# Reordering the engines' work where attention gives way to the experts

**Profiler page.** The page is one execution under the profiler, slowest core; times in us unless marked ns, Lnnn a source line. Parts: engine busy times, 40 slices in busy tenths (PEclk is TensorE's granted clock), DMA queues, the critical chain, the costliest instruction groups (busy, mean ns, idle before and its releaser), DMA issues. The chain is left out here.

```text
span 368.7 us, 9030 instructions
## 1 busy us (share of the span) xinstructions
PE 335.7 (91%) x2558; PEld 315.3 (85%) x2558; DVE 288.2 (78%) x905; ACT 223.6 (61%) x529; POOL 221.0 (60%) x305
## 2 busy tenths in 40 slices
PE   7999899999999989968799999999999999999750
PEld 3889799999999779867799999999999999999650
DVE  4664578888889878785888888988988988888950
ACT  4573544444443366855588688688787778878600
POOL 2183103222222348669897787787888888876751
PEclk9899999999999999999999999999999999999965
DMA  8999944333332164865557557656656756755121
GB/s 258 329 349 349 422 176 134 119 118 120 120 121 73 41 212 112 250 140 160 163 151 231 163 153 244 172 150 228 181 155 208 202 156 190 220 159 142 17 29 14
DMA packets 31811, 63.88 MB, mean 173 GB/s; under 512 B 3566, under 2 KB 21948, under 8 KB 31660
## 3 DMA queue, kind: packets, MB, share of 16 engines
q1 hardware_dynamic: 24300, 54.90, 45.5%
q0 software_dynamic: 6416, 7.66, 10.8%
q10 hardware_dynamic: 1072, 1.05, 0.9%
HBM read 55.72 MB, written 7.88 MB: 173 GB/s over the span
## 5 line engine op out<-in xcount | busy, mean ns | idle before, releaser
L664 PE MATMUL psum<-xT_slot,w_now 128*128 128x128 f32 x928 | 110.8, 278 | 4.2 <-ACT xT_slot L1256 2.1
L664 PEld LDWEIGHTS psum<-xT_slot,w_now 128*128 128x128 f32 x928 | 105.8, 192 | 9.0 <-issue 5.5
L1265 ACT ACTIVATE hT_sb<-psum,b1T 128x128 f32<-128x128 f32 x232 | 65.7, 365 | 47.2 <-PE psum L664 20.3
L1357 POOL TENSOR_TENSOR rstd<-var,minus_half 128x1 f32<-128x1 f32 x40 | 54.8, 1370 | 19.6 <-DVE var L889 13.7
L1365 POOL DMA_INDIRECT slots<-ent,slot_i x22 | 23.9, 1084 | 53.2 <-DVE ent L930 42.6
L1401 POOL DMA_INDIRECT out<-y_out,row_now x29 | 48.9, 1686 | 6.5 <-issue 6.2
L1389 POOL TENSOR_TENSOR xb_slot<-x_slot,norm_sb 128x256 f32 (+1 forms) x29 | 45.6, 1572 | 3.0 <-PE psum L642 3.0
L673 PE MATMUL psum<-w_hi_even,h_hi_even 128*128 128x256 f32 x120 | 36.3, 302 | 5.6 <-DVE h_lo_even L1053 5.6
L1044 DVE TENSOR_TENSOR w_lo_even<-w_sb,w_hi_even 128x1024 fp32r<-128x1024 f32 x30 | 36.5, 1219 | 0.8 <-issue 0.8
L1044 DVE TENSOR_TENSOR w_lo_odd<-w_sb,w_hi_odd 128x1024 fp32r<-128x1024 f32 x28 | 35.9, 1284 | 0.7 <-issue 0.7
L1032 DVE SCALAR_TENSOR_TENSOR y_mid<-y_mid,rstd,norm_sb 128x256 f32<-128x256 f32 x29 | 21.3, 735 | 19.1 <-POOL rstd L1357 19.1
(11 more groups left out here) (187 smaller groups left out, 834.8 us busy)
## 6 DMA issues: line engine op xcount, KB each, us to landing
w_now<-w SPq DMA_DIRECT2D x29, 1024.0 KB, 5.1
w_sb<-w SPq DMA_DIRECT2D x8, 1024.0 KB, 11.7
adj_sb<-adj SPq DMA_DIRECT2D x10, 677.0 KB, 4.1
norm_sb<-norm_rows SPq DMA_DIRECT2D x1, 3072.0 KB, 16.6
out<-x_res SPq DMA_DIRECT2D x11, 128.0 KB
xf_rows<-xf_now SPq DMA_DIRECT2D x11, 128.0 KB
xf_early<-xf_now SPq DMA_DIRECT2D x7, 128.0 KB, 1.8
x_res<-x SPq DMA_DIRECT2D x3, 256.0 KB, 5.3
```

What stands on the lines that cost most here:

```text
L664: m = pe.matmul(psum[:, 2 * u + b, f * P:(f + 1) * P], w1_now[:, u, c, at:at + P], xT_slot[:, u, c, :], start=(c == 0), stop=(c == DC - 1))
L1265: m = act.activation(hT_sb[:, c * P:(c + 1) * P], psum[:, 2 * u + b, f * P:(f + 1) * P], ACT.Relu, bias=bias[:, c:c + 1])
L1357: pool.tensor_tensor(rstd2[:], var2[:], minus_half[:, 0:1], ALU.pow).then_inc(done, 1)
```

**Old kernel.**

- time, median of 3 runs (lowest to highest): 368.03 us (367.95 to 371.01)
- the profiled execution's own time, its span: 370.51 us, 368.7 us
- busy PE, DVE, ACT, POOL: 91%, 78%, 61%, 60% of the span
- granted PE clock, 40 to 345 us: 1.00
- PE busy, 100 to 120 us: 20.00 of 20 us
- PE busy, 120 to 140 us: 17.28 of 20 us
- PE busy, 140 to 190 us: 42.70 of 50 us
- PE busy, 200 to 220 us: 19.52 of 20 us

**Task.**

```python
def reference(x, adj, ...):
    x = x + gnn(_layernorm(x), adj, adj, Wq, bq, Wk, bk, Wv, bv)
    return x + ffn(_layernorm(x), router_w, w1, b1, w2, b2, gamma, beta)

def gnn(x, s, e, ...):
    q, k, v = x @ Wq.T + bq, x @ Wk.T + bk, x @ Wv.T + bv
    return softmax(q @ k.T / 16 + s + e) @ v

def ffn(x, ...):
    gate_vals, idx = top_k(x @ router_w, 2)
    gates = softmax(gate_vals)
    for e in range(8):
        h = relu(x @ w1[e] + b1[e]) @ w2[e] + b2[e]        # 256 -> 1024 -> 256
        w = sum(where(idx == e, gates, 0))
        out += w[:, None] * layernorm(x + h, gamma[e], beta[e])
    return out
```

**Change tried.** The seam's order is redone on all five engines. Nothing that is computed changes. TensorE turns the first table inside the scores of the last tile and the last tile's probabilities ahead of the low part of the tile before, and sums the last tile in another bank. VectorE finds the last maxima ahead of low parts; the list of units is cut into `count_blocks`, `find_columns` and `list_units`, which stand in different places. SyncE's store of a tile is cut in two. ScalarE and GpSimd get new orders for the first units.

```diff
@@ SyncE: store_tile is cut into store_rows (waits x1_ready) and store_normed (waits xf_ready) @@
-            store_tile(T - 3)
             sp.wait_ge(experts_ready, 1)
             sp.wait_ge(q_ready, T)
+            load_w1(0, 0)
+            store_rows(T - 3)
+            store_normed(T - 3)
             sp.wait_ge(s_done, SB * T)
-            load_w1(0, 0)
             load_w1(1, 1)
...
                 load_w1(i, i % 2)
                 if i == 2:
-                    store_tile(T - 1)
+                    store_rows(T - 1)
+                if i == 3:
+                    store_normed(T - 1)
@@ TensorE @@
-            def scores(t):
+            def scores(t, with_table=False):
                 pe.wait_ge(q_ready, t + 1)
                 for b, (k0, kn) in enumerate(KEY_BANKS):
+                    if with_table and b == SB - 1:
+                        pe.wait_ge(rank_taken, t - 2)
+                        turn_table(0)
...
+            for t in range(EARLY_TILES, T - 1):
                 turn_probs(t)
+                scores(t + 1, with_table=(t == T - 2))
                 pe.wait_ge(x1_ready, t)
                 weigh_high(t)
+                pe.wait_ge(rank_taken, t - 1)
+                if t == T - 2:
+                    pe.wait_ge(slots_ready, 1)
+                rank_tile(t - 1, count=(t == EARLY_TILES))
+                if t == T - 2:
+                    turn_probs(T - 1, lows_open=True)
                 weigh_low(t)
+            weigh_high(T - 1, bank=2)
+            for u in range(2):
+                pe.wait_ge(x_gathered[u], 16)
...
+            weigh_low(T - 1, bank=2)
+            pe.wait_ge(rank_taken, T - 2)
+            rank_tile(T - 2)
...
+            pe.wait_ge(xT_ready, 2)
             layer1(0, 0)
             pe.wait_ge(rank_taken, T - 1)
             rank_tile(T - 1, count=True)
+            pe.wait_ge(x1_ready, T)
             layer1(1, 1)
...
             layer2(2, 0)
+            pe.wait_ge(rank_taken, T)
+            turn_table(1)
             layer1(4, 0)
             turn_x(5, 1)
-            pe.wait_ge(rank_taken, T)
-            turn_table(1)
@@ VectorE, tiles 1 to 8, then tile 9 by itself @@
                 find_slots(t - 1)
+                if t == EARLY_TILES + 1:
+                    find_columns(0)
+                    list_units(0)
                 find_gates(t - 1)
                 if t == EARLY_TILES:
-                    list_units(0)
+                    count_blocks(0)
+            add_attention(T - 3)
+            take_sum(T - 2)
+            invert_sum(T - 2)
+            take_scores(T - 1, (T - 1) % 2, with_table=True)
+            find_members(T - 3)
+            take_lows(T - 2)
+            norm_x(T - 3)
+            find_slots(T - 3)
+            find_gates(T - 3)
@@ VectorE, last tile and first units @@
-            find_gates(T - 2)
+            dve.wait_ge(pv_done, T - 1)
+            take_lows(T - 1)
+            add_attention(T - 2)
+            take_sum(T - 1)
+            invert_sum(T - 1)
+            find_members(T - 2)
...
             split_w2(0, 0, e, 0)
+            norm_x(T - 2)
+            find_slots(T - 2)
+            add_attention(T - 1, bank=2)
+            find_members(T - 1)
+            find_gates(T - 2)
             split_w2(0, 0, e, 1)
-            add_attention(T - 1)
-            find_members(T - 1)
-            split_w2(1, 1, e, 0)
+            norm_x(T - 1)
             split_h(0, 0, 0)
-            split_w2(1, 1, e, 1)
+            find_slots(T - 1)
+            split_w2(1, 1, e_next, 0)
             split_h(0, 0, 1)
-            find_slots(T - 1)
-            norm_x(T - 1)
+            find_gates(T - 1)
+            split_w2(1, 1, e_next, 1)
             split_h(1, 1, 0)
-            find_gates(T - 1)
+            count_blocks(1)
             split_h(1, 1, 1)
+            find_columns(1)
+            step(2, 0, first=True)
             list_units(1)
-            step(2, 0, first=True)
             step(3, 1, first=True)
@@ ScalarE: unit 1's weight split and the gate of tile 9 go behind both take_xT @@
             take_xT(0, bank=0)
+            take_xT(1, bank=1)
+            split_w2(1, 1, expert_of(1))
+            exp_gap(T - 2)
@@ GpSimd @@
+            store_slots(T - 4)
+            store_slots(T - 3)
+            rsqrt(T - 2, moments2_ready, rstd2_ready)
+            pool.wait_ge(norm_loaded, 16)
+            add_bias(0, 0)
+            gather(2, 0, xf_early)
             add_bias(1, 1)
+            rsqrt(T - 1, moments2_ready, rstd2_ready)
             gather(3, 1, xf_early)
             store_slots(T - 2)
             store_slots(T - 1)
-            rsqrt(0, y_moments, y_rstd)
             add_bias(2, 0)
             gather(4, 0, xf_early)
+            rsqrt(0, y_moments, y_rstd)
+            read_table(1, T)
+            add_bias(3, 1)
             pool.wait_ge(x1_stored, 16 * (T + 1))
             add_rows(0, 0, True)
-            add_bias(3, 1)
+            rsqrt(1, y_moments, y_rstd)
             gather(5, 1, xf_early)
-            rsqrt(1, y_moments, y_rstd)
-            read_table(1, T)
+            add_bias(4, 0)
             add_rows(1, 1)
-            add_bias(4, 0)
```

More of the change, by code:

```diff
@@ L388, in _, with store_rows @@
                 .then_inc(table_ready, 16)
-            def store_tile(t):
+            def store_rows(t):
                 rows = TAIL if t == T - 1 else P
@@ L396, in store_tile, with store_normed @@
                     sp.dma_start(out[N:N + P, :], x_res[:, 0, :]).then_inc(x1_stored, 16)
+            def store_normed(t):
+                rows = TAIL if t == T - 1 else P
                 sp.wait_ge(xf_ready, t + 1)
@@ L420, in _ @@
                 if t > 0:
-                    store_tile(t - 1)
-            store_tile(T - 3)
+                    store_rows(t - 1)
+                    store_normed(t - 1)
             sp.wait_ge(experts_ready, 1)
             sp.wait_ge(q_ready, T)
+            load_w1(0, 0)
+            store_rows(T - 3)
+            store_normed(T - 3)
             sp.wait_ge(s_done, SB * T)
-            load_w1(0, 0)
             load_w1(1, 1)
-            store_tile(T - 2)
+            store_rows(T - 2)
+            store_normed(T - 2)
             for i in range(2, EARLY + 1):
@@ L550, in scores, with turn_probs @@
                     m.then_inc(s_done, 1)
-            def turn_probs(t):
+            def turn_probs(t, lows_open=False):
                 for j in range(T):
                     if j % CHUNKS_PER_BANK == 0:
+                        if lows_open:
+                            pe.wait_ge(pT_lo_ready, PT_BANKS * (t - 1) + j // CHUNKS_PER_BANK + 1)
                         pe.wait_ge(p_ready, SB * t + j // CHUNKS_PER_BANK + 1)
@@ L560, in turn_probs, with weigh @@
                 m.then_inc(pT_done, 1)
-            def weigh(p, v, b, first=False, last=False):
+            def weigh(p, v, b, bank, first=False, last=False):
                 m = None
@@ L565, in weigh, with weigh_high, weigh_low @@
                     rows = min(P, N - j * P)
-                    m = pe.matmul(psum[:, 6, 0:D + E], p[0:rows, j, :], v[0:rows, j, 0:D + E],
+                    m = pe.matmul(psum[:, bank, 0:D + E], p[0:rows, j, :], v[0:rows, j, 0:D + E],
                                   start=(first and j == 0), stop=(last and j == T - 1))
                 return m
-            def weigh_high(t):
+            def weigh_high(t, bank=6):
                 for b in range(PT_BANKS):
                     pe.wait_ge(pT_hi_ready, PT_BANKS * t + b + 1)
-                    weigh(pT_hi, v_hi, b, first=True)
-                    weigh(pT_hi, v_lo, b)
-            def weigh_low(t):
+                    weigh(pT_hi, v_hi, b, bank, first=True)
+                    weigh(pT_hi, v_lo, b, bank)
+            def weigh_low(t, bank=6):
                 for b in range(PT_BANKS):
                     pe.wait_ge(pT_lo_ready, PT_BANKS * t + b + 1)
-                    m = weigh(pT_lo, v_hi, b, last=True)
+                    m = weigh(pT_lo, v_hi, b, bank, last=True)
                 m.then_inc(pv_done, 1)
@@ L625, in _ @@
                 weigh_low(t)
-            for t in range(EARLY_TILES, T):
+            assert T == EARLY_TILES + 4
+            for t in range(EARLY_TILES, T - 1):
                 turn_probs(t)
-                if t + 1 < T:
-                    scores(t + 1)
+                scores(t + 1, with_table=(t == T - 2))
                 pe.wait_ge(x1_ready, t)
-                if t == EARLY_TILES + 2:
-                    pe.wait_ge(rank_taken, t - 1)
-                    turn_table(0)
                 weigh_high(t)
[L635 to L643, removed]
-                weigh_low(t)
-                if t == EARLY_TILES + 2:
-                    pe.wait_ge(slots_ready, 1)
-                    rank_tile(t - 1)
+                pe.wait_ge(rank_taken, t - 1)
[4 more added lines that the diff above has]
+                    turn_probs(T - 1, lows_open=True)
+                weigh_low(t)
```

(106 more changed lines are left out.)

**Effect.** Change in run time: -1.1%.

The changed kernel took 364.66 us (median of 6 runs, 363.99 to 365.57) beside 368.39 us for the kernel before (6 runs, 366.69 to 371.01). The ratio is 0.9887, with a 95% interval from 0.985 to 0.9924: about 1.1% faster, 3.7 us by the medians.

A forecast was written before the change was run, and what follows sets the result against it. TensorE was taken to bound the kernel, gains coming only from its seam waits: 6.5 us of gains less a 1.5 us charge gave 5.0 us, from 368.0 to 363.0 us, with 8 chances in 10 between 359.8 and 367.6 us.

The forecast's parts named there:

- The bound: TensorE bounds the kernel before and after, working 39.20 of 40 us deep in the units; gains come only from its seam waits.
- Weights of unit 3: In the seam, these weights no longer stand behind the store of the last normed tile; a 1.1 us wait goes nearly whole.
- Gather of unit 4: In the seam, this gather goes ahead of the experts' first rsqrt; most of a 1.8 us wait goes.
- Second table: In the seam, the second table read goes ahead of the row additions; a 1.7 us wait goes nearly whole.
- First gathers: In the seam, the first table's slots precede the last score bank's maximum, so these leave earlier; 1.1 us goes nearly whole.
- first unit list: In the seam, two thirds of this list leave the chain of the next tile's maxima; 0.8 us goes nearly whole.
- Charge for VectorE and GpSimd: 1.5 us lost: two tiles' slots, gates and norms precede unit 0's second low part; GpSimd's longer list can hold an rsqrt.
- The way to a slower kernel: The table's transpose, ahead of the last score bank, waits for a late read: 4 us beyond losing every gain, 372 us.

**Why the prediction came out as it did.**

The prediction was 363.0 us from 368.0, a gain of 5.0 us, with a range of 359.8 to 367.6 us. Measured were 364.66 us and 3.7 us. The way and the range were right, the size was a third too large. That the sum came so near is in part luck: its terms missed in both directions.

The main cause of the outcome: PE, which sets the pace of the whole kernel, stands still for less time between the last tiles and unit 5, because the last tiles' work and the first units' work on VectorE and GpSimd were reordered together. Its waits there came to 10.1 us before (118 to 196 us) and come to 6.7 us after (116.5 to 194.5 us, the same stretch counted from tile 8's product of high values and low probabilities). In the traces the change brings the units 3.65 us forward, and it takes both halves. With only the attention half of the change kept (the orders of the first expert units put back), the kernel took 369.01 us, ratio 0.9996, and 0.76 us were left in the trace at unit 8; with only the first units' orders kept, 367.18 us, ratio 0.9942, and 1.01 us. At a like mean clock, 0.980 to 0.982, the kernel before took 367.50 and 368.15 us, each half 366.61 us or more, both halves 364.33 to 364.90 us. The attention half alone brought layer 1 of unit 3 2.94 us forward and lost it at one place: GpSimd waited 5.78 us for unit 0's variance ahead of unit 4's gather, and PE 4.75 us for the rows. Moving that gather (with one bias ahead of it) before the wait brought the same kernel to 366.26 us, ratio 0.9927, 2.32 us in the trace. The whole change gains 1.3 us more than that in the traces; no run shows by itself which step these are.

- The bound was right. PE worked 39.20 us in 40 deep in the units before and 39.18 after, and what was won in the seam arrived at the end: 3.65 us at unit 8, 3.60 us at the last layer 2.
- Weights of unit 3, 1.1 us: they came whole (1.26 us between layer 2 of unit 1 and layer 1 of unit 3), but the reason given was only one of two. In the kernel with the attention half alone, which has the store of the last normed tile ahead of the weights again, the wait was gone as well. There the store itself goes sooner (142.21 us, 149.54 us before).
- Gather of unit 4, 1.8 us "nearly whole": half came. Layer 2 of unit 2 won 0.92 us on layer 1 of unit 3, because PE then waits 0.93 us for low parts at the same place. And the place of the gather was worth 1.6 us with the attention half alone, where unit 0's variance is late. With that gather and its bias alone put back behind unit 0's rsqrt in the changed kernel, the kernel took 365.61 us, ratio 0.9891, and the trace shows no loss at unit 8.
- Second table, 1.7 us: this is the term that failed whole. The wait for the table went, but from the start of layer 2 of unit 2 to that of layer 2 of unit 3, the stretch that holds the table's transpose in both kernels, nothing was won (8.92 us before, 9.09 us after). Unit 5's gather, 1.07 us, and low parts, 0.36 us, took its place. The prediction took each wait that goes for time won at the end ("each moves the end"); other waits stood close behind this one.
- First gathers and first unit list, 1.1 + 0.8 us: more came, 3.81 us at layer 1 of unit 0. The wait of 0.78 us for the last tile's high parts, left out of the sum, was among it: the three waits ahead of that start came to 2.67 us, and the other 1.1 us lies in the work around them, which went faster without them (most at the transposes of the last but one tile's probabilities, 1.12 us to the next start instead of 1.56). With the maxima put back behind the low parts, that start was 2.17 us later and the kernel took 365.89 us, ratio 0.9937.
- Charge for VectorE and GpSimd, 1.5 us for work that comes to stand ahead of unit 0's low part: too small, though put at the right place. Of the 3.81 us, 1.68 us reached layer 2 of unit 0, which needs a low part from VectorE, so 2.1 us were lost there. Most of that shows as the new wait of 1.7 us for the last members. With the last tile's rank moved behind layer 1 of unit 1, that wait was gone, layer 2 of unit 0 started 0.23 us sooner and the time was the same, 365.21 us: the low parts, not the rank, set that start. The waits for low parts in the seam came to 3.5 us together, 2.6 before. The list ahead of that low part was misread, too: the slots, gates and norm of tile 9 stood ahead of it before as well (136.73 to 138.48 us). New there are the last tile's norm and slots alone, some 1.1 us, about as much as the half split of 1.21 us that left.
- The way to a slower kernel, a late table inside the scores, did not come about: the first table's transpose stood at 123.78 us with no wait named ahead of it.

The terms came to 6.5 us and the charge to 1.5; at unit 8 the traces show 3.65. What is missing lies in the second table and unit 4's gather: of 3.5 us, 0.75 came (0.92 - 0.17). The first gathers, the list and the charge, 0.4 us together in the prediction, came to 1.68 us, and the weights to 1.26 instead of 1.1; they made up for part of it.

**What to carry to other kernels.**

A wait in the profile says who came last, not what comes next when that one is mended. At a seam, follow the second engine's list to its own time of arrival before a wait is booked as a gain; here a wait of 1.7 us for a table went and nothing was won. Two reorders that give little each may be worth trying together, where one makes work early and the other takes away the place at which it would wait: 0.76 and 1.01 us alone, 3.65 together. And align two traces at a matmul ahead of the change before their spans are compared: 2.5 of the 6.1 us between these two spans lay outside the seam.

**What the runs showed of the hardware.**

With the attention half of the change alone, PE waited 4.75 us for unit 4's rows. After that wait the clock granted to PE was the lower of its two levels (about 0.5 of 2.4 GHz) for some 3 us, and each matmul of layer 2 took 0.41 us instead of 0.28. Windows of that kernel, columns as in the earlier trace rows:

```profile
160.00:163.00 3.00, 0.00 (x0) 0.00 (x0) 2.89 (x9) 2.13 (x7) 2.76 (x4) 1.00 0.75 249
163.00:166.00 3.00, 2.53 (x12) 2.53 (x13) 1.43 (x1) 1.58 (x5) 2.69 (x5) 0.51 0.64 188
166.00:169.00 3.00, 3.00 (x26) 3.00 (x25) 2.21 (x4) 0.79 (x1) 2.63 (x4) 0.92 0.23 51
```

The layer 2 behind the wait took 4.11 us from its start to the next layer (163.81 to 167.92 us), 2.95 us in the kernel before. The Trainium skill's page "TensorE: Matmul & The Clock Gate", section "What's actually happening", says that a clock gate passes 4 pulses of 8 to the engine when it has been idle; the 0.51 here agrees. The waits of 1.9 us and less in the seam of the kernel before left the clock at 1.00 in its trace.

How long it stays low differs from execution to execution. Ahead of the last layer 2 PE waits 2.98 us before and 2.87 us after, and in both the clock drops; windows of the kernel before, then of the changed one:

```profile
350.00:352.00 2.00, 1.26 (x6) 1.29 (x7) 1.89 (x7) 0.00 (x0) 1.59 (x2) 0.51 0.00 0
352.00:354.00 2.00, 2.00 (x11) 2.00 (x11) 1.10 (x3) 0.00 (x0) 0.86 (x3) 0.50 0.54 66
354.00:356.00 2.00, 2.00 (x11) 1.90 (x9) 0.00 (x0) 0.00 (x0) 1.53 (x2) 0.50 0.01 4
```

```profile
345.00:347.00 2.00, 1.30 (x6) 1.33 (x7) 1.89 (x7) 0.00 (x0) 1.59 (x2) 0.56 0.00 0
347.00:349.00 2.00, 2.00 (x13) 2.00 (x12) 1.07 (x3) 0.00 (x0) 0.86 (x3) 0.58 0.56 66
349.00:351.00 2.00, 1.11 (x10) 0.91 (x8) 0.75 (x2) 0.00 (x0) 1.53 (x2) 1.00 0.02 4
```

Before, it stayed at about 0.5 to the end of the layer; after, it rose on the way, and the layer was some 1 us shorter. The work at that place is the same in both kernels, so the change has no part in that. The timed runs of the attention half alone spread with the mean clock in the same way: 366.61 to 367.23 us at 0.981, 369.23 to 370.54 us at 0.965 to 0.970, the rest between. So its timed ratio, 0.9996, also holds what a low clock took from some executions, as the time of the kernel before does (0.972 in the middle), and its one trace, at 0.981, doesn't show all of that.

A gather can meet a weight transfer. Unit 4's gather, issued at 158.58 us in the attention half alone, was used 4.9 us later (163.47 us); issued at 158.55 us in the changed kernel with the rsqrt ahead of it, it was used 3.2 us later (161.77 us), PE waiting for it in both. In the first the next unit's weights, 1024 KB, were sent off at 159.5 us, and the DMA engines were full when the rows came; in the second the next weights went at 161.2 us. Windows of the first, then of the second:

```profile
161.00:162.00 1.00, 0.00 (x0) 0.00 (x0) 0.89 (x6) 0.98 (x4) 1.00 (x1) 1.00 0.75 279
162.00:163.00 1.00, 0.00 (x0) 0.00 (x0) 1.00 (x2) 0.98 (x3) 1.00 (x2) 1.00 1.01 410
```

```profile
160.00:161.00 1.00, 0.47 (x5) 0.28 (x3) 0.96 (x4) 0.19 (x1) 0.83 (x1) 1.00 0.32 102
161.00:162.00 1.00, 0.23 (x3) 0.24 (x3) 0.68 (x2) 0.97 (x5) 0.97 (x2) 1.00 0.08 29
```

The busy share of DMA (next to last column) is 0.75 and 1.01 ahead of the arrival in the one, 0.32 and 0.08 in the other. The Trainium skill's page "DMA: Bandwidth & Descriptors", section "Issuing engines are not separate DMA queues", says that transfers started by different engines end up on the same 16 DMA engines and interleave; these rows fit that, though no run took the weights away to show it.
